# A patch projection started ahead of the filter network, with the FFN weights loaded a row later and split partly on GpSimd

## What was changed

- The identity and the projection weights are called for first, the image's chunks no longer wait for the filter's constants.
- Only the first angle of the filter network stands ahead of the projection weights' split. The other filter matmuls are put at the ends of the first four halves, its VectorE steps between the steps of rows one and two, its sines and exponentials after certain chunk halves on ScalarE. Rows one and two are unrolled.
- The FFN weights are called for after the first chunk half of row two, and split in rows three and four. GpSimd multiplies each piece by 64, ScalarE casts it to fp16, GpSimd subtracts to get the low part; VectorE has no part in it.

```diff
...
-        SPLIT_ROWS = (1, 3)
+        SPLIT_ROWS = (2, 4)
...
-        f_mm, f_dve, f_act, wsp_hi, wsp_lo = (sem(s) for s in ("f_mm", "f_dve", "f_act", "wsp_hi", "wsp_lo"))
+        f_mm, f_dve, f_act, wsp_hi, wsp_lo, wsp_scaled = (
+            sem(s) for s in ("f_mm", "f_dve", "f_act", "wsp_hi", "wsp_lo", "wsp_scaled"))
+        f_ps = acc[:, 7, 0:L]
...
+            sp.dma_start(ident[:, :], ident_d).then_inc(proj_in, 16)
+            sp.dma_start(wp_raw, wprojT.rearrange("(k p) e -> p k e", p=P)).then_inc(proj_in, 16)
             for k in range(KC):
-                if k == 0:
-
-                    sp.wait_ge(consts_in, 16 * 7)
                 sp.dma_start(xr[:, k, :], x_chunks[:, k // 2, k % 2, :]).then_inc(chunk_in[k], 16)
                 if k == 0:
-                    sp.dma_start(ident[:, :], ident_d).then_inc(proj_in, 16)
-                    sp.dma_start(wp_raw, wprojT.rearrange("(k p) e -> p k e", p=P)).then_inc(proj_in, 16)
                     sp.dma_start(bp[:, :], b_proj.partition_broadcast(P)).then_inc(proj_in, 16)
...
-            act.wait_ge(consts_in, 16 * 7)
-            for n in range(2):
-                act.wait_ge(f_dve, 7 * n + 8)
-                act.activation(hid, ang, ACT.Sin).then_inc(f_act, 1)
-            act.wait_ge(f_dve, 16)
-            for h in range(2):
-                act.activation(decay[:, h, :], t_s, ACT.Exp, scale=f3[:, 6 + h:7 + h]).then_inc(f_act, 1)
             act.wait_ge(proj_in, 16 * 3)
             act.activation(wp[:, 0, :, :], wp_raw, ACT.Copy, scale=WSCALE).then_inc(wsp_hi, 1)
 
...
-            act.dma_start(w_raw[:, 0:W1F].rearrange("p (e h) -> p e h", e=E),
-                          w1[:, 0:P, :].rearrange("e c h -> c e h")).then_inc(wraw_in, 16)
...
+            def load_ffn_weights():
+
+                act.dma_start(w_raw[:, 0:W1F].rearrange("p (e h) -> p e h", e=E),
+                              w1[:, 0:P, :].rearrange("e c h -> c e h")).then_inc(wraw_in, 16)
...
+            def filter_sin(n):
+                act.wait_ge(f_dve, 7 * n + 9)
+                act.activation(hid, ang, ACT.Sin).then_inc(f_act, 1)
+
+            def filter_decay():
+                for h in range(2):
+                    act.activation(decay[:, h, :], t_s, ACT.Exp, scale=f3[:, 6 + h:7 + h]).then_inc(f_act, 1)
 
             def split_high(piece):
+                act.wait_ge(wsp_scaled, piece + 1)
                 v = bass.ds(piece * PIECE, PIECE)
-                act.activation(w_hl[:, 0, v], w_raw[:, v], ACT.Copy, scale=WSCALE).then_inc(wsp_hi, 1)
+                act.activation(w_hl[:, 0, v], w_raw[:, v], ACT.Copy).then_inc(wsp_hi, 1)
...
             order(0, 0, 0)
             order(1, 0, 1)
-            for n in range(2 * KC):
-                high_part(n, n)
-                order((n + 2) % (2 * KC), (n + 2) // (2 * KC), n + 2)
-            act.wait_ge(wraw_in, 64)
+            for q in range(2 * KC * SPLIT_ROWS[0]):
+                n, gy = q % (2 * KC), q // (2 * KC)
+                high_part(n, q)
+                order((n + 2) % (2 * KC), gy + (n + 2) // (2 * KC), q + 2)
+                if q == 1:
+                    filter_sin(0)
+                if q == 2 * KC:
+                    filter_sin(1)
+                    load_ffn_weights()
+                if q == 2 * KC + 2:
+                    filter_decay()
...
-            pe.matmul(tp[0][0:FO, 0:L], fw1_s, z_s, start=True, stop=True).then_inc(f_mm, 1)
-            pe.wait_ge(f_act, 1)
-            pe.matmul(tp[1][0:FO, 0:L], fw2_s, hid, start=True, stop=True).then_inc(f_mm, 1)
-            pe.wait_ge(f_act, 2)
-            for h in range(2):
-                pe.matmul(tp[0][0:96, 512 * h:512 * h + L], fw3_s[:, 96 * h:96 * h + 96], hid,
...
-            pe.wait_ge(f_dve, 18)
+            pe.matmul(acc[0:FO, 0, 0:L], fw1_s, z_s, start=True, stop=True).then_inc(f_mm, 1)
+
+            def filter_layer(q):
+
+                if q == KC - 1:
+                    pe.wait_ge(f_act, 1)
+                    pe.matmul(f_ps[0:FO, :], fw2_s, hid, start=False, stop=True, skip_group_check=True)
+                elif q == 3 * KC - 1:
+                    pe.wait_ge(f_act, 2)
+                    pe.matmul(f_ps[0:96, :], fw3_s[:, 0:96], hid, start=False, stop=True, skip_group_check=True)
+                elif q == 4 * KC - 1:
+                    pe.matmul(f_ps[0:96, :], fw3_s[:, 96:D], hid, start=False, stop=True, skip_group_check=True)
+
             pe.wait_ge(proj_in, 16 * 3)
+            pe.wait_ge(f_dve, 3)
             pe.wait_ge(wsp_lo, 1)
 
             def turn(n, q):
@@ -274,13 +300,18 @@
                     pe.matmul(o, xh[:, s, t], wp[:, 0, k, :], start=(k == 0 and i % 2 == 0), stop=False,
                               skip_group_check=True)
                     pe.matmul(o, xh[:, s, t], wp[:, 1, k, :], start=False, stop=False, skip_group_check=True)
+                    if isinstance(q, int) and i == HALF - 1:
+                        filter_layer(q)
                     mm = pe.matmul(o, xl[:, s, t], wp[:, 0, k, :], start=False, stop=(k == KC - 1),
                                    skip_group_check=True)
                     if i + 1 in [i1 for _, i1 in OUT]:
                         mm.then_inc(half_acc, 1)
 
             turn(0, 0)
-            with pe.Fori(0, G - 1) as gy:
+            for q in range(2 * KC * SPLIT_ROWS[0]):
+                turn((q + 1) % (2 * KC), q + 1)
+                project(q % (2 * KC), q, q // KC)
+            with pe.Fori(SPLIT_ROWS[0], G - 1) as gy:
...
-            for n in range(2):
-                dve.wait_ge(f_mm, n + 1)
-
-                f_step(dve.tensor_scalar(ang, tp[n][0:FO, 0:L], fc[:, n:n + 1], fc[:, 2:3], ALU.add, ALU.mult))
-                f_step(dve.tensor_scalar(nr, ang, 1 / (2 * math.pi), MAGIC, ALU.mult, ALU.add))
...
             f_step(dve.tensor_scalar(f3[:, 6:8], f3[:, 2:4], -1.0, None, ALU.mult))
-            for h in range(2):
-                dve.wait_ge(f_mm, 3 + h)
+
+            def filter_angle(n, part):
+
+                if part == 0:
+                    f_step(dve.tensor_scalar(ang, (acc[0:FO, 0, 0:L], f_ps[0:FO, :])[n], fc[:, n:n + 1], fc[:, 2:3],
+                                             ALU.add, ALU.mult))
+                elif part == 1:
+                    f_step(dve.tensor_scalar(nr, ang, 1 / (2 * math.pi), MAGIC, ALU.mult, ALU.add))
...
+                    f_step(dve.scalar_tensor_tensor(ang, nf, -TWO_PI[1], ang, ALU.mult, ALU.add))
...
+
+            def filter_taps(h):
                 dve.wait_ge(f_act, 3 + h)
-                dve.scalar_tensor_tensor(kp[:, h, P - 1:PADDED], tp[0][0:96, 512 * h:512 * h + L], f3[:, h:h + 1],
-                                         decay[:, h, :], ALU.add, ALU.mult).then_inc(f_dve, 1)
-                nd[0] += 1
-            dve.wait_ge(f_dve, nd[0])
...
+                f_step(dve.scalar_tensor_tensor(kp[:, h, P - 1:PADDED], f_ps[0:96, :], f3[:, h:h + 1],
+                                                decay[:, h, :], ALU.add, ALU.mult))
+
+            def filter_end(hn):
+
+                if hn == 0:
+                    filter_angle(1, 0)
+                if hn in (2, 3):
+                    filter_taps(hn - 2)
+
+            dve.wait_ge(f_mm, 1)
+            for part in range(4):
+                filter_angle(0, part)
             dve.wait_ge(wsp_hi, 1)
             dve.scalar_tensor_tensor(wp[:, 1, :, :], wp_raw, WSCALE, wp[:, 0, :, :], ALU.mult,
                                      ALU.subtract).then_inc(wsp_lo, 1)
-
-            def split_low(piece):
-                dve.wait_ge(wsp_hi, piece + 2)
-                v = bass.ds(piece * PIECE, PIECE)
-                dve.scalar_tensor_tensor(w_hl[:, 1, v], w_raw[:, v], WSCALE, w_hl[:, 0, v], ALU.mult,
-                                         ALU.subtract).then_inc(wsp_lo, 1)
...
-            def half_steps(half, hn, first=False, last=False, piece=None):
...
                 for k in range(1, KC):
-                    if piece is not None:
-                        split_low(piece + k - 1)
                     low_part(half * KC + k, q0 + k)
                     if not first:
                         statistics(hn - 1, SHARE[k - 1], SHARE[k])
+                    if isinstance(hn, int) and hn == 1 and k in (2, 3, 4):
+                        filter_angle(1, k - 1)
                 tokens_out(hn, 1 + HALF * hn, (0,))
                 if not last:
-                    if piece is not None:
-                        split_low(piece + KC - 1)
                     low_part(half * KC + KC, q0 + KC)
-                tokens_out(hn, 1 + HALF * hn, (1, 2))
+                tokens_out(hn, 1 + HALF * hn, (1,))
+                if isinstance(hn, int):
+                    dve.wait_ge(half_acc, len(OUT) * KC * (hn + 1))
+                    filter_end(hn)
+                tokens_out(hn, 1 + HALF * hn, (2,))
+                if isinstance(hn, int) and hn == 3:
```

(100 more changed lines are left out.)

## The program it belongs to

```python
h = patchify(x) @ W_proj.T + b_proj            # 196 tokens an image
h = concatenate([cls_tok, h])                  # 197
# filter: z has 3 features for each of the 197 positions
k = sin(freq * (z @ w1.T + b1))
k = sin(freq * (k @ w2.T + b2))                # 16 wide
k = (k @ w3.T + b3) * exp(-t * deltas_abs)     # 197 taps x 192 channels
h = h + fft_conv(layernorm(h), k) + layernorm(h) * bias
x = layernorm(h)
e = argmax(x @ Wg + bg)                        # one of 4 experts
h = h + gelu(x @ W1[e] + b1[e]) @ W2[e] + b2[e]
```

## Baseline

| | before |
|---|---|
| time, median of 3 (lowest to highest) | 1609.93 us (1608.96 to 1610.26) |
| the profiled execution's time | 1608.8 us |
| its span | 1607.0 us |
| PE (TensorE matmul) busy | 1399.0 us, 87% |
| DVE (VectorE) busy | 1120.1 us, 70% |
| ACT (ScalarE) busy | 850.9 us, 53% |
| POOL (GpSimd) busy | 758.6 us, 47% |

### Its profile

How to read it: one execution, slowest core, us unless ns; L and a number is a source line. 1 busy time by engine, 2 the same in 40 slices (tenths; PEclk the granted TensorE clock), 3 DMA queues, 4 the chain that set the end, 5 groups by cost and what they waited for, 6 DMA issues and landing times.

```text
span 1607.0 us, 48057 instructions
## 1 busy us (share of the span) xinstructions
PE 1399.0 (87%) x14109; PEld 1302.8 (81%) x14110; DVE 1120.1 (70%) x2115; ACT 850.9 (53%) x1583; POOL 758.6 (47%) x888
## 2 busy tenths in 40 slices
PE   5899999999969996537549888888999999999997
PEld 5899999999969996425438877777889899898987
DVE  3687777777775566897747665655677777777775
ACT  4575555555533331637536555555556566565664
POOL 1111222222225541327768888888655555455454
PEclk9999999999989998556769999999999999999999
DMA  8557464464314444002242222222211111111121
GB/s 278 216 204 293 141 228 179 140 228 180 137 42 131 131 129 143 3 13 78 79 148 87 90 88 90 87 90 83 74 59 52 56 56 57 57 52 59 48 64 32
DMA packets 80265, 176.81 MB, mean 110 GB/s; under 512 B 11994, under 2 KB 61080, under 8 KB 79582
## 3 DMA queue, kind: packets, MB, share of 16 engines
q1 hardware_dynamic: 55218, 124.38, 23.5%
q0 software_dynamic: 20224, 40.72, 7.2%
q10 hardware_dynamic: 4780, 11.20, 2.1%
HBM read 130.06 MB, written 47.47 MB: 110 GB/s over the span
## 4 chain that ended last, share of the span: by engine, by line
PE 28%; POOL 11%; issue 10%; DMA 5%; DVE 4%; ACT 1%; POOLq 1%; DVEq 1%; ACTq 0%
PE cps L1106 14%; PE cps L1121 12%; POOL rows L756 7%; DMA out<-H 5%; POOL out L1192 2%; DVE bn L807 2%; POOL H L1183 1%; PE cps L1096 1%; PE cps L1097 1%; DVEq L807 1%; POOL H L1182 0%; DVE hTl L863 0%; ACT H L1010 0%; DVE H L954 0%; POOLq L745 0%
## 5 line engine op out<-in xcount | busy, mean ns | idle before, releaser
L1106 PE MATMUL cps<-H,w1s 128*128 128x256 f16 x3150 | 450.0, 274 | 9.1 <-ACT H L1024 4.7
L1121 PE MATMUL cps<-w2s,H 128*128 x3780 | 418.8, 247 | 41.2 <-DVE H L945 30.6
L1024 ACT ACTIVATE H<-cps,b1s 128x256 f32<-128x256 f32 x630 | 297.9, 473 | 274.0 <-PE cps L1106 246.2
L1121 PEld LDWEIGHTS cps<-w2s,H 128*128 128x128 f16 x3780 | 325.5, 98 | 75.0 <-issue 58.1
L1106 PEld LDWEIGHTS cps<-H,w1s 128*128 x3150 | 300.0, 98 | 40.0 <-issue 14.9
L274 PE MATMUL acc<-wp,xh 128*128 128x192 f16 x1176 | 291.5, 248 | 9.9 <-DVE xl L356 9.8
L276 PE MATMUL acc<-wp,xh 128*128 128x192 f16 x1176 | 291.0, 247 | 0.0
L277 PE MATMUL acc<-wp,xl 128*128 128x192 f16 x1176 | 291.0, 247 | 0.0
L1192 POOL DMA_INDIRECT out<-H x210 | 224.8, 1070 | 140.0 <-issue 139.4
L952 DVE CAST H<-H 128x512 f16<-128x512 f32 x315 | 146.7, 466 | 160.1 <-ACT H L1024 155.2
L424 POOL COPY H<-xr 128x384 f32<-128x384 f32 x168 | 85.5, 509 | 363.6 <-PE tp L261 348.1
(11 more groups left out here) (152 smaller groups left out, 2062.9 us busy)
## 6 DMA issues: line engine op xcount, KB each, us to landing
xr<-x SPq DMA_DIRECT2D x84, 896.0 KB, 4.6
H<-rows SPq DMA_DIRECT2D x105, 196.0 KB
skew<-kpad SPq DMA_DIRECT2D x48, 394.0 KB, 3.4
wsplit<-H ACTq DMA_DIRECT2D x1, 5376.0 KB, 14.9
out<-H POOLq DMA_INDIRECT x210
rows<-H,dest POOLq DMA_INDIRECT x197, 2.4
w1s<-wsplit SPq DMA_DIRECT2D x2, 1536.0 KB, 9.5
H<-w ACTq DMA_DIRECT2D x1, 2304.0 KB, 42.5
```

Source lines behind the costliest of these rows:

```text
L1024: act.activation(gel[:, b, :], ps[:, bank, 0:TS], ACT.Gelu, bias=b1s[:, bass.ds(NB * ex + b, 1)], scale=1 / WSCALE).then_inc(gel_done, 1)
L1106: mm = pe.matmul(o, w1s[:, h, bass.ds(ex * HID + part * W1F + b * P, P)], mov, start=(n == 0), stop=(n == 4))
L1121: mm = pe.matmul(o, g[:, s, b, t], w2s[:, h, bass.ds(ex * (NB * D) + b * D, D)], start=(b == 0 and j == 0 and n == 0), stop=(b == NB - 1 a ...
```

## Forecast, written ahead of the run

TensorE was taken to bound the patch projection, its idle time there being what can be won. About 15 us won minus 4 to 5 lost gave about 10 us: 1600 us, range 1593.5 to 1607.

## Timing with the edit

Run time stayed within half a per cent, up by 0.29%.

| | after |
|---|---|
| time, median of 17 (lowest to highest) | 1614.42 us (1611.99 to 1616.87) |
| before, on the same chips, median of 17 | 1609.93 us (1608.26 to 1612.33) |
| ratio, 95% interval | 1.0029 [1.0021, 1.0036] |
| the profiled execution's time, its span | 1613.69 us, 1611.9 us |
| PE busy | 1401.0 us, 87% |

The kernel became 4.5 us slower. The two profiled spans differ by 4.9 us, and stage B's first VectorE step moves by 4.8 us, from 463.95 to 468.75 us: all of it arises in stage A.

The account below looks back on a forecast made before the run.

Parts of the forecast that it names:

- 8 us of waiting for the FFN weights: Before row three: weights called for at row two should just land; most of 8 us of waiting and slow clock returns.
- The start near 13 us: TensorE's first transpose, at 19.78 us before, comes near 13 us with only the first angle ahead: about 7 us won.
- just fits: GpSimd's order and two split steps, together 2.35 us, fit the about 2.4 us of TensorE's 28 matmuls per chunk half.
- The danger that was named: Contention stretches GpSimd's split steps by half, 24 pieces take about 3.3 us each, 20 us lost, near 1620 us; slower 0.09.
- Filter steps in the stream: In stage A, later filter matmuls in TensorE's stream and delays to ScalarE's high parts cost 4 to 5 us together.
- The parts that were named: Filter matmuls on TensorE, 1 to 2 us; sine, exponential, table loads and weight calls delaying ScalarE's high parts, 2 to 3 us.

## Looking back

### Why the prediction was wrong

Forecast were 1600 us and a gain of 10 us: 7 us at the start and 8 us of waiting for the FFN weights won, 4 to 5 us lost to filter steps in the stream, nothing lost by splitting the weights on GpSimd. Measured were 1614.4 us, 4.5 us slower than before.

**The main cause: the FFN weights were called for a row later, and landed after they were needed.** The prediction said that, called for at row two when the image's burst has passed, they would just land by row three, and that most of 8 us of waiting would come back. They were issued from 53.0 us on, and the last 2.3 MB took 34.6 us; GpSimd was free for row three at 77.3 us and got them near 89.5 us. The wait moved from the end of row one to the end of row two and, with the slow clock behind it, went from about 7.6 to about 9.2 us. With the call alone put back to where the kernel before had it (8.9 us), and the split left in rows three and four, no engine waited for the weights and the kernel took 1603.9 us: 10.5 us less than the changed kernel, 6 us less than before. Splitting a row later would have hidden the load; calling a row later took that back. A call at 22.5 us gave 1605.7 us. The step that failed is the landing time, which was assumed and not computed. The page of before had it: 42.5 us from issue to landing for the 2.3 MB part. The image's next burst had not been counted either: from 60 to 80 us the transfers were busy all the time, at 248 and 408 GB/s.

The Trainium skill's page "DMA: Bandwidth & Descriptors", section "Rules for kernel authors", says to issue a DMA early and to wait on its semaphore late, so that its fixed setup cost overlaps; the traces agree, and show it of the whole transfer: 34.4 and 34.6 us for the same one called for near 24.5 and near 55 us, and only the early one hidden.

**The start near 13 us, 7 us won.** The mechanism was right, the constants' landing was not. The estimate let them land a little after 5.82 us. Called for at the same time as the image's chunks, they landed at 13.60 us, the first angle and the projection weights' split came behind them, and the first turn at 18.63 us, 1.15 us earlier than before. With the image's chunks waiting for the constants again, and nothing else changed, the constants landed at 6.62 us, the first turn came at 11.95 us and the kernel took 1606.6 us, 7.8 us less. The Trainium skill's same page, section "Issuing engines are not separate DMA queues", says that DMAs of all issuing engines run on the same 16 engines and interleave; the trace agrees: some 92 KB of constants, issued from ScalarE, came 7.8 us later once SyncE's chunks were called for beside them.

**Splitting on GpSimd "just fits" into a chunk half.** It did not, for two reasons. Its steps were longer: two of up to 0.92 us were estimated from a subtraction of 788 elements; the subtraction took 1.03 us and the multiplication 1.32 us. GpSimd was busy all the time, and a piece came every 2.75 us against 2.5 us of TensorE. And VectorE, which had no part in the split any more, was slowed beside it, a term that was put at nothing: its small copies of statistics took 1.18 us on average, where they take 0.27 us in rows without the split, it was busy for 9.90 of 10 us, and TensorE waited for its low part. The two rows took 69.6 us in place of 60.4 us without extra work. With the multiplication left out the copies took 0.54 us, the rows 65.1 us and the kernel 1611.6 us. With the split back on VectorE, which does both steps in 0.61 us, the copies took 0.27 us, the rows 64.9 us and the kernel 1607.7 us; some 2.4 us of that gain came from the wait for the weights, which moved to ScalarE with it. What each of the two reasons is worth alone is not shown. The danger that was named, 20 us by contention that stretches GpSimd's steps by half, did not come so: the stretching was seen on VectorE's copies, and the split on GpSimd lost the two rows about 4.5 us.

**Filter steps in the stream, 4 to 5 us lost.** Too much: by the lengths of rows one and two, without their waits and the slow clock, the inserted matmuls, sines and exponentials cost about 2 us; no run took them out alone. The parts that were named, 1 to 2 and 2 to 3 us, add up to 3 to 5.

Against the kernel before, the lengths of the rows give 1.15 us won at the start, and lost 1.6 us by the longer wait, about 1.4 us in rows one and two by the filter steps and 2.8 us in the two split rows, the filter's last VectorE steps among them: 4.7 us in sum. Against the forecast the weights' term missed by nearly 10 us, the start by 6 and the split by 3, and the filter steps were put 3 us too high.

Undone alone, the late call, the order of the first loads and the split on GpSimd give back 10.5, 7.8 and 6.7 us. Each is more than the 4.5 us by which the kernel got slower, and undoing any one makes it faster than before. With the weights called for at 22.5 us, the constants first and the split on VectorE together, the changed kernel took 1596.8 us, 0.9917 [0.99, 0.9933] of before. The single gains do not add (25.1 us, or 23.3 us with the call at 22.5 us, against 17.7 us). Part of that is shown: the wait before row three was shortened by more than one of them, and in the run with all three TensorE stood still for 1.95 us in front of row five and went on at a granted clock of 0.66, and that row took 1.5 us longer. The rest is open.

### What to carry to other kernels

A load that is put off has to be checked against its time from issue to landing in the profile, under the traffic it will meet, and against the moment its consumer comes free; moving the consumer back and the call with it hides nothing. When a wait that kept big loads behind small ones is taken away, look at who needs the small ones: here 92 KB of constants held the first filter matmul back for 7.8 us. Before work goes to an idle engine, price each of its steps there by the same kind of operation, and compare the sum with the beat of the engine that sets the pace, not with the engine's share of busy time. Look also at what the engines beside it lose: here VectorE's copies took four times as long beside GpSimd's steps.

### What the hardware showed that was not expected

On GpSimd a multiplication by a constant, one input of 448 fp32 elements, took 1.32 us, longer than a subtraction of two inputs (1.03 us), and a copy of 384 elements 0.50 us. The multiplication writes fp32 in place and the subtraction fp16; what that makes of the difference was not tried. The Trainium skill's page "GPSIMD Engine Reference", section "Engine selection", calls one-input operations on GpSimd roughly line-rate and two-input ones about twice as slow as VectorE; here the multiplication is the slower one, and the measurement decides.

VectorE's copies of 4 to 8 elements per partition took 1.18 us on average, up to 2.30 us, while GpSimd multiplied and subtracted, 0.54 us while it only subtracted, and 0.27 us in rows without the split. VectorE's subtraction of the low part kept its length of about 1.08 us throughout.
